# Attention across heads: expert rows added through PE and ScalarE, sums taken inside the exponentials, the choice of experts later in its slot

**Profiler page.** One profiled execution on the slowest core, in us unless ns is written; L12 is line 12 of the kernel. 1 busy time (PEld: TensorE's weight loads), 2 busy tenths in 40 slices (PEclk: granted clock), 3 DMA queues, 4 the chain that ended last, 5 costly groups with the idle time before them and its releaser, 6 DMA issues.

```text
span 1244.8 us, 29913 instructions
## 1 busy us (share of the span) xinstructions
PE 1003.1 (81%) x9560; PEld 783.8 (63%) x9561; DVE 743.3 (60%) x2063; ACT 699.2 (56%) x2111; POOL 756.1 (61%) x1120
## 2 busy tenths in 40 slices
PE   2799988989889951999995799888889715999991
PEld 0455555555555531999995477666667615999990
DVE  1477778787778831444444486977768641444444
ACT  1377777867767740655553566656565422555550
POOL 6755457657657233555554778799977562655561
PEclk9999999999999975999998599888897856999995
DMA  7200000000000006667664100000000036766757
GB/s 241 99 2 2 2 6 14 11 10 15 13 12 17 10 22 137 170 192 197 188 194 117 35 18 17 18 18 18 14 16 13 22 69 148 200 190 193 198 166 203
DMA packets 97455, 100.41 MB, mean 81 GB/s; under 512 B 13504, under 2 KB 67448, under 8 KB 97222
## 3 DMA queue, kind: packets, MB, share of 16 engines
q1 hardware_dynamic: 79942, 78.41, 23.1%
q0 software_dynamic: 9728, 16.95, 4.2%
q10 hardware_dynamic: 7680, 3.70, 1.5%
HBM read 76.72 MB, written 25.41 MB: 82 GB/s over the span
## 4 chain that ended last, share of the span: by engine, by line
PE 48%; POOL 18%; issue 14%; DVE 11%; ACT 5%; DMA 3%; POOLq 1%; SPq 0%; ACTq 0%; DVEq 0%
PE bank L954 9%; POOL rows_out L753 7%; PE bank L798 6%; PE bank L809 5%; PE bank L1335 4%; PE bank L1296 3%; PE bank L1256 3%; POOL rows_in L616 3%; PE bank L1251 2%; PE bank L1277 2%; DVE NMP L1491 2%; POOL SETTLE L752 2%; ACT bank L1013 1%; PE bank L936 1%; DMA PT<-rows_out 1%
## 5 line engine op out<-in xcount | busy, mean ns | idle before, releaser
L774 ACT ACTIVATE QT<-bank,B 128x128 f32<-128x128 f32 x704 | 201.4, 368 | 201.0 <-PE bank L798 200.2
L753 POOL DMA_INDIRECT rows_out<-Y,XI x176 | 174.7, 993 | 90.5 <-POOL SETTLE L752 76.3
L1434 ACT ACTIVATE PT<-bank 128x512 f32<-128x512 f32 x320 | 187.8, 602 | 68.8 <-PE bank L1277 68.5
L798 PE MATMUL bank<-XIT,PT 128*128 128x128 f32 x1408 | 191.5, 280 | 6.8 <-issue 6.8
L809 PE MATMUL bank<-W,QT 128*128 x1408 | 186.4, 275 | 1.3 <-ACT QT L774 1.3
L798 PEld LDWEIGHTS bank<-XIT,PT 128*128 128x128 f32 x1408 | 174.7, 195 | 10.1 <-issue 9.4
L895 POOL TENSOR_TENSOR PT<-PT 128x512 f32<-128x512 f32 x128 | 157.5, 1261 | 37.2 <-ACT PT L997 36.9
L809 PEld LDWEIGHTS bank<-W,QT 128*128 128x128 f32 x1408 | 171.5, 192 | 1.7 <-issue 1.6
L616 POOL DMA_INDIRECT rows_in<-XG,POS x128 | 126.8, 991 | 46.8 <-issue 35.3
L1296 PE MATMUL bank<-KT,QT 48*128 48x384 bf16 (+3 forms) x512 | 124.0, 314 | 5.1 <-DVE NMP L1487 2.1
L1489 DVE TENSOR_REDUCE PX<-bank 128x4 f32<-128x512 f32 x128 | 88.1, 691 | 63.2 <-PE bank L1277 62.4
(11 more groups left out here) (197 smaller groups left out, 2097.1 us busy)
## 6 DMA issues: line engine op xcount, KB each, us to landing
PT<-in_w_dram SPq DMA_DIRECT2D x176, 256.0 KB
XI<-rows_in SPq DMA_DIRECT2D x176, 65.0 KB
W<-in_w2pack_dram SPq DMA_DIRECT2D x4, 1536.0 KB, 13.5
PT<-rows_out SPq DMA_DIRECT2D x24, 256.0 KB, 3.5
rows_out<-Y,XI POOLq DMA_INDIRECT x176, 3.3
X<-in_h_dram SPq DMA_DIRECT2D x8, 256.0 KB, 4.8
rows_in<-XG,POS POOLq DMA_INDIRECT x128, 2.4
PT<-rows_out ACTq DMA_DIRECT2D x8, 256.0 KB, 5.9
```

The costliest lines, as they stand in the source:

```text
L753: pool.indirect_dma_start(out=rows_out, out_offset=bass.IndirectOffsetOnAxis(ap=XI_I[:, u, D + 1:D + 2], axis=0), in_=Y[:, u % 4, :], in_o ...
L774: a = act.activation(HT[:, u % 2, c, :], psH[u % 2][:, c * P:(c + 1) * P], ACT.Gelu, bias=B1[:, bass.ds(e * FC + c, 1)])
L798: mm = pe.matmul(psH[u % 2][:, c * P:(c + 1) * P], W1[:, u, c * P:(c + 1) * P], XIT[:, u % 2, :], start=True, stop=True)
L1434: act.activation(PT[:, m % PT_SLOTS, :], psB[m % 2][:, :], ACT.Exp, scale=float(D) ** -0.5).then_inc(exp_done, 1)
```

**Timings so far.**

| what | before |
|---|---|
| median of 3 runs, us | 1248.7 (1243.5 to 1250.8) |
| profiled execution: its own time, us | 1246.57 |
| profiled execution: span, us | 1244.8 |
| mean granted TensorE clock | 0.909 of full |
| busy share PE / VectorE / ScalarE / GpSimd | 81% / 60% / 56% / 61% |
| third stage, about | 690 to 1000 us |
| one tile there, without the choice (728.08 to 735.39) | 7.3 us |
| four tiles there, with the choice (841.43 to 878.81) | 37.4 us |
| busy in those four tiles: PE / VectorE / ScalarE / GpSimd | 31.7 / 30.6 / 23.5 / 33.9 us |

**Reference program.**

```python
x = L0_attn_a_h
x = x + _L0_attn_a_ref(_layernorm(x), Wqvk, Wo)          # causal, 16 heads of 8
x = x + _L0_ffn_ref(_layernorm(x), ...)                  # 24 experts, best 2 per token
x = x + _L0_attn_b_ref(_layernorm(x), Wq, bq, Wdown, bdown, Wup, bup, Wout, bout)
x = x + _L0_ffn_ref(_layernorm(x), ...)

# _L0_attn_b_ref: 16 heads of one token against 16 heads of the same token
att = jnp.einsum('bthd,btgd->bthg', q, k) / jnp.sqrt(jnp.float32(Dh))
att = jax.nn.softmax(att, axis=-1)
out = jnp.einsum('bthg,btgd->bthd', att, v)
return out.reshape(B, T, D) @ Wout + bout

# _L0_ffn_ref, its end
out = jnp.einsum('bse,besd->bsd', combine, y)
return out + x
```

**Change tried.** In the third stage:

- From the third group on, the addition of the two experts' rows to X moves from GpSimd to PE and ScalarE: PE runs three 128x512 matmuls with the identity (`gather`), ScalarE copies the result into X (`gathered`), both at the end of the last slot of a group.
- Each of the 16 exponentials of a tile gets `accum_out`, and VectorE's reduction into ASUM goes.
- Adding EPS and negating the mean move from GpSimd to VectorE (`add_eps`), and so does `keep_more`; GpSimd keeps the power and the product behind it (`power`). It takes the power of the route ahead of the numbers.
- VectorE's first two steps of the choice (`route_top` 0 and 1) no longer stand between its sums and its maximum, but behind its weighted values, later in the same slot.

```diff
@@ -246,7 +251,7 @@
         AMX = sb("AMX", [P, 2, H])
         spent_qs = QS[:, :, :, :].rearrange("p r t c -> p (r t c)").bitcast(F32)
         PROD2 = [x.rearrange("p (g h d) -> p g h d", g=H, h=H) for x in (weights[:, 16 * FF:20 * FF], spent_qs)]
-        ASUM = sb("ASUM", [P, H])
+        ASUM = sb("ASUM", [P, 2, H])
         ARS = sb("ARS", [P, 2, H])
         BWV = spent_o[:, 4 * D:6 * D].rearrange("p (a d) -> p a d", a=2)
         BWVT = spent_o[:, 6 * D:8 * D].rearrange("p (a t) -> p a t", a=2)
@@ -294,6 +298,7 @@
         psXI, psH, psY = banks[0:2], banks[2:4], banks[4:6]
 
         psP, psF, psS = banks[0:2], banks[2], banks[4:6]
+        psY2 = psS[1][:, :].rearrange("p (t d) -> p t d", t=GT)
         EX = [banks[i][:, 0:H * H].rearrange("p (h g) -> p h g", h=H) for i in (3, 6)]
 
 
@@ -443,6 +448,29 @@
             group = slice(par * GT, (par + 1) * GT)
             deviation(pool, n, MEAN[:, group, :], RSD[:, group], SHIFT[:, group], f_var, f_pow, f_rstd)
 
+        def add_eps(dve, n, stats, var_done, done):
+
+            dve.wait_ge(var_done, n + 1)
+            dve.tensor_scalar(stats[:, :, 0], stats[:, :, 0], -1.0, None, ALU.mult)
+            dve.tensor_scalar(stats[:, :, 1], stats[:, :, 1], EPS, None, ALU.add).then_inc(done, 1)
+
+        def power(pool, n, stats, rsd, shift, eps_done, power_done, done):
+
+            pool.wait_ge(eps_done, n - GROUPS + 1)
+            pool.tensor_tensor(rsd, stats[:, :, 1], NHALF[:, :], ALU.pow).then_inc(power_done, 1)
+            pool.wait_ge(power_done, n - GROUPS + 1)
+            pool.tensor_tensor(shift, stats[:, :, 0], rsd, ALU.mult).then_inc(done, 1)
+
+        def group_power(pool, n, par):
+
+            group = slice(par * GT, (par + 1) * GT)
+            power(pool, n, MEAN[:, group, :], RSD[:, group], SHIFT[:, group], f_eps, bf_pow, f_rstd)
+
+        def route_power(pool, n):
+            wait(pool, r_xg, n)
+            wait(pool, r_xadd, n)
+            power(pool, n, MEG, RSG[:, :], SHG[:, :], r_eps, br_pow, r_rstd)
+
         def route_stats(dve, n, T0, i):
             if i == 0:
                 wait(dve, r_var, n)
@@ -586,11 +614,11 @@
             if i == 3:
                 dve.tensor_copy(POS[:, par, :, :], POSF[:, :, :]).then_inc(r_pos, 1)
 
-        def keep_more(pool, n):
-
-            wait(pool, r_xadd, n)
-            pool.wait_ge(r_rstd, n + 1)
-            pool.tensor_scalar(RSG1[:, :], RSG[:, :], 1.0, None, ALU.add).then_inc(r_more, 1)
+        def keep_more(dve, n):
+
+            wait(dve, r_xadd, n)
+            dve.wait_ge(r_rstd, n + 1)
+            dve.tensor_scalar(RSG1[:, :], RSG[:, :], 1.0, None, ALU.add).then_inc(r_more, 1)
 
         def keep_scaled(act, n, T0):
 
@@ -840,7 +868,7 @@
             wait(eng, f_done, n)
             eng.wait_ge(f_yc[ph][par], (g - par) * (32 // buffers) + 32)
             eng.tensor_tensor(y[:, 0], y[:, 0], y[:, 1], ALU.add).then_inc(f_ysum, 1)
-            eng.wait_ge(f_ysum, n + 1)
+            eng.wait_ge(f_ysum, 2 * ph + g + 1)
             eng.tensor_tensor(x, x, y[:, 0], ALU.add).then_inc(f_done, 1)
 
         def experts_dve(dve, ph):
@@ -898,24 +926,19 @@
             def slot(T, s, g):
                 if exists(T + 1):
                     products(T + 1, (s + 1) % RING)
-                if s % GT == 0:
-                    if 1 <= g + 1 < GROUPS:
-                        group_deviation(pool, GROUPS + g + 1, (g + 1) % 2)
-                    if routed(g - 2):
-                        route_numbers(pool, GROUPS + g - 2, g % 2, GT * (g - 2))
-                    if 2 <= g + 2 < GROUPS:
-                        combine(pool, 0, g + 2, g % 2)
+                if s % GT == 0 and 1 <= g + 1 < GROUPS:
+                    group_power(pool, GROUPS + g + 1, (g + 1) % 2)
+                if s % GT == 3 and routed(g - 1):
+                    route_power(pool, GROUPS + g - 1)
+                if s % GT == 0 and routed(g - 2):
+                    route_numbers(pool, GROUPS + g - 2, g % 2, GT * (g - 2))
                 if s % GT == 1 and routed(g - 3):
                     route_settle(pool, GROUPS + g - 3)
-                if s % GT == 3 and routed(g - 1):
-                    wait(pool, r_xadd, GROUPS + g - 1)
-                    route_deviation(pool, GROUPS + g - 1)
-                    keep_more(pool, GROUPS + g - 1)
                 if s % GT > 0 and routed(g - 3):
                     rows = (((0, 0), (0, 1), (1, 0)), ((1, 1), (2, 0), (2, 1)), ((3, 0), (3, 1)))[s % GT - 1]
                     route_send(pool, GROUPS + g - 3, (g - 3) % 2, rows)
 
-            group_deviation(pool, GROUPS, 0)
+            group_power(pool, GROUPS, 0)
             over_eights(slot)
 
         def attb_pe(pe):
@@ -950,10 +973,21 @@
                 if half == 0:
                     pe.wait_ge(b_p2, T + 1)
                     wait(pe, b_wv, T - 1)
+                    if s % GT == 3 and T // GT + 3 < GROUPS:
+                        pe.wait_ge(f_done, T // GT + 4)
                 for v in range(half * H // 2, (half + 1) * H // 2):
                     mm = pe.matmul(psS[s % 2][:, 0:D], IDF[:, :], PROD2[s % 2][:, v, :, :], start=(v == 0), stop=(v == H - 1))
                 if half == 1:
                     mm.then_inc(b_sum, 1)
+
+            def gather(m, T):
+
+                y = YC[:, 2 + m % 2]
+                pe.wait_ge(f_yc[0][m % 2], (m - m % 2) * 16 + 32)
+                wait(pe, b_wv, T - 1)
+                for i, rows in enumerate((y[:, 0], y[:, 1], tiles_at(X, GT * m, GT))):
+                    mm = pe.matmul(psY2, IDF[:, :], rows, start=(i == 0), stop=(i == 2))
+                mm.then_inc(f_gather, 1)
 
             def slot(T, s, g):
                 if s % GT == 0 and routed(g - 3):
@@ -976,6 +1010,8 @@
                     keys(T + 3, (s + 3) % RING)
                 if s % GT == 1 and routed(g - 2):
                     route_logits(pe, GROUPS + g - 2)
+                if s % GT == 3 and 2 <= g + 3 < GROUPS:
+                    gather(g + 3, T)
 
             over_eights(slot)
 
@@ -1007,11 +1043,18 @@
 
             def exps(T, s):
                 act.wait_ge(b_max, T + 1)
-                wait(act, b_red2, T - 1)
+                wait(act, b_rs, T - 1)
                 wait(act, b_p2, T - 1)
                 for h in range(H):
-                    a = act.activation(EX[s % 2][:, h, :], ATT[:, s % 2, h, :], ACT.Exp, bias=AMX[:, s % 2, h:h + 1])
+                    a = act.activation(EX[s % 2][:, h, :], ATT[:, s % 2, h, :], ACT.Exp, bias=AMX[:, s % 2, h:h + 1],
+                                       accum_out=ASUM[:, s % 2, h:h + 1])
                 a.then_inc(b_ex, 1)
+
+            def gathered(m):
+
+                act.wait_ge(f_gather, m - 1)
+                act.wait_ge(f_done, m)
+                act.activation(tiles_at(X, GT * m, GT), psY2, ACT.Copy).then_inc(f_done, 1)
 
             def slot(T, s, g):
                 if s % GT == 0 and routed(g - 3):
@@ -1038,6 +1081,8 @@
                         route_normalize(act, GROUPS + g - 2, g % 2, GT * (g - 2), t)
                 if s % GT == 1 and routed(g - 2):
                     route_second(act, GROUPS + g - 2, g % 2)
+                if s % GT == 3 and 2 <= g + 3 < GROUPS:
+                    gathered(g + 3)
 
             normalize(0, 0, 0)
             over_eights(slot)
@@ -1053,8 +1098,6 @@
                     dve.wait_ge(b_prod, 4 * (T + 1))
                     wait(dve, b_ex, T - 1)
                     dve.tensor_reduce(ATT[:, s % 2], PROD[:, s % 2], AX.X, ALU.add).then_inc(b_att, 1)
-                if s % GT == 2 and routed(g - 2):
-                    route_top(dve, GROUPS + g - 2, 0)
                 if exists(T):
                     dve.wait_ge(b_att, T + 1)
                     dve.tensor_reduce(AMX[:, s % 2, :], ATT[:, s % 2], AX.X, ALU.max, negate=True).then_inc(b_max, 1)
@@ -1063,16 +1106,12 @@
                     dve.tensor_tensor(tile_at(X, T - 3), tile_at(X, T - 3), psF[:, 0:D], ALU.add).then_inc(b_x, 1)
                 if exists(T - 1):
                     dve.wait_ge(b_ex, T)
-                    dve.tensor_reduce(ASUM[:, :], EX[V % 2], AX.X, ALU.add).then_inc(b_red2, 1)
                     wait(dve, b_sum, T - 2)
                     dve.tensor_tensor(PROD2[V % 2],
                                       EX[V % 2].rearrange("p h g -> p g h").unsqueeze(3).broadcast_to([P, H, H, HD]),
                                       VB[:, V].unsqueeze(2).broadcast_to([P, H, H, HD]), ALU.mult).then_inc(b_p2, 1)
-                    dve.wait_ge(b_red2, T)
                     wait(dve, b_wv, T - 2)
-                    dve.reciprocal(ARS[:, V % 2, :], ASUM[:, :]).then_inc(b_rs, 1)
-                if s % GT == 2 and routed(g - 2):
-                    route_top(dve, GROUPS + g - 2, 1)
+                    dve.reciprocal(ARS[:, V % 2, :], ASUM[:, V % 2, :]).then_inc(b_rs, 1)
                 if exists(T - 2):
                     dve.wait_ge(b_sum, T - 1)
                     dve.wait_ge(b_rs, T - 1)
```

(19 more changed lines are left out.)

**Effect.** The kernel now needs 3.7% more time.

The changed kernel takes 1297.2 us (median; 1287.6 to 1299.4) against 1248.6 us before. The ratio is 1.037, with a 95% interval of 1.034 to 1.040, so it is slower by 48.6 us. The forecast was 1300 us.

What follows compares the result with a forecast made beforehand. The prediction took ScalarE's list, with the waits on its own results, to bound each tile of the third stage. It summed 1248.7 - 27 (later choice) + 30 (gather) + 54 (sums) - 6 (slack) = 1300 us, range 1240 to 1335 us.

Steps and rivals of the forecast that it cites:

- ScalarE closes the loop: Third stage: ScalarE's exponentials, other work and wait for the queries make 7.2 us of a 7.3 us tile; lengthening them lengthens it.
- The sums inside: Third stage's exponentials: summing inside them costs ScalarE an estimated 1.7 us per tile, 54 us for 32 tiles, before slack.
- 6 us of slack: Third stage: some slack absorbs part of the 54 us for the sums inside the exponentials, taking off 6 us.
- The gather: Third stage: ScalarE is held about 5 us by PE's work and its own copy in each of six groups, costing 30 us.
- The later choice: Third stage: moving the choice behind the weighted values saves ScalarE's waits, about 4.5 us in six routed groups, 27 us.
- The way to the other side: Third stage: sums cost ScalarE nothing, gather fits existing waits, only 27 us gained: 1222 us; faster by over 0.5%: chance 0.17.

**Why the prediction was right, and where its terms were off.**

The main cause of the measured outcome: each of the 512 exponentials of the third stage got a readout of its sum, an instruction of 186 ns on ScalarE. It spreads the exponentials from 0.20 to 0.29 us apart, 1.5 us more for each of 32 tiles, on the engine whose list closes the loop of a slot (one slot of the software pipeline handles one tile). With these sums as the only change the kernel took 1290.2 us against 1245.5 us, a ratio of 1.035; with them taken out of the whole change it fell from 1297.2 to 1257.4 us, from a ratio of 1.037 to 1.010.

- **ScalarE closes the loop although it is the least busy of the four.** The forecast added up its exponentials (3.23 us), 1.8 us of other work and a wait of 2.2 us that hangs on its own copy, 7.2 us of a slot of 7.3 us, and said that what lengthens this list lengthens the tile. Right: of the 45.2 us by which the third stage shrank when the sums were taken out of the exponentials again, 42.9 us were busy time of ScalarE. VectorE, relieved of a reduction of 0.42 us in each tile, only waited longer: it was busy for 9.3 us less in a stage 45.2 us longer.
- **The sums inside, 54 us less 6 us of slack, 48 us.** The sizes were guessed between 0.8 and 3.0 us for a tile, at 1.7. The trace shows 1.5 us, or 48 us for 32 tiles. Measured, the cost was 45 us with the sums as the only change (47.1 us in the third stage), and in the whole change 40 us by the medians, 34 us by the ratios to the kernel before run beside each, and 45.2 us in the stage. That a guess between such wide bounds came so close is luck. The slack was there, but something else used it up: in the whole change ScalarE's wait for PE's transpose of the input tile got 11.5 us shorter, and its waits for the queries and for the gather 15.2 us longer, in a stage where TensorE's granted clock stood at 0.82 instead of 0.92. The forecast had no term for that.
- **The gather, 30 us.** The forecast had ScalarE held for about 5 us in each of six groups, by the second half of PE's sum, the keys, three wide matmuls and its own copy. With its copy of 0.6 us it was held for 6.3 us in the mean: it waited 5.7 us (34.0 us in all), at most 7.9 us. Since its wait for PE's transpose of the input tile got 10.8 us shorter, less than that was lost: with GpSimd adding the rows again the whole change was faster by 30 us (23 us by the ratios), and its third stage by 30.5 us. Right in mechanism, and near in size because two errors cancel.
- **The later choice, a gain of 27 us.** This step missed in size. Alone it gave 15 us. Its third stage got 18.9 us shorter, 3.2 us in a group instead of 4.5. The forecast put the two waits of ScalarE down to the logits, 1.8 us in each group for the maximum and 2.7 us for PE's transpose of the input tile. The first was right: it fell from 10.6 to 0.6 us in all. The second was over-priced: it came 23 times in the stage, and without the logits in the way it still came 21 times; it fell by 5.0 us, where 16 us were counted. The forecast also put the work of GpSimd off the loop. But GpSimd was busy for 33.9 us of a group of 37.4 us, and in the kernel with only the later choice its products and sends hold 42% of the chain of waits. That GpSimd capped the gain is likely, but not shown: with 7.4 us less work for it, and 8.3 us more for VectorE, the stage was only 1.3 us shorter.
- **The sum.** -27 + 30 + 54 - 6 = +51 us came to +48.6 us. Measured in parts: both costs together 76 us (forecast 78), and what was left of the change with both put back 29 us of gain (forecast 27). This last agreement is partly luck: the forecast placed all of the gain in the third stage, which got only 20.2 us shorter. In the third stage the terms were 45.2 and 30.5 us lost and 20.2 us gained, against 48, 30 and 27: these parts add up to 55.5 us, the forecast to 51 us, and the whole change lost 52.4 us there and 48.6 us in all. Part of the nearness is that a gain and a cost were both priced too high.
- **The way to the other side**, at 1222 us, asked that sums and gather cost nothing. The kernel with both put back shows about what that would have been, 1221.1 us, though only 20.2 us of its gain lie in the third stage, where the forecast placed it all.

**What to carry to other kernels.**

A busy share doesn't say who sets the pace: add up one engine's list for one slot together with the waits that hang on its own results, and compare the sum with the slot's length. A reduction folded into many short instructions pays its readout once for each of them; here it put 16 x 0.09 us on an engine in the loop to save one instruction of 0.42 us on an engine that had time. And before a wait is priced at its full length, count the slots in which it occurs, also where its supposed cause does not, and look at how busy the next engine is in that stretch: it may cap the gain.

**What the runs showed of the hardware.**

- An ACTIVATE of ScalarE with `accum_out` appears in the trace as two instructions, the second an ACTIVATION_READ_ACCUMULATOR of 186 ns. In a row of such pairs it adds 0.09 us to each step (0.29 against 0.20 us). The Trainium skill ("ScalarE: Activation LUTs", What ACT_TABLE_LOAD costs) says that back-to-back ACTIVATEs overlap by about 93 ns. An estimate by its formula for a tile of 128x16 is 293 ns for one exponential, and a step of 200 ns. The trace agrees with the step (0.20 us), but has 254 ns for the length, so an overlap of 54 ns.
- The readout overlaps its neighbours too: 0.19 us long, it lengthens the step by 0.09 us.
- The six wide matmuls of a gather took 2.84 us where the granted clock was 1.00 (in four of six groups), but 4.53 us from 872.0 us on, where it was 0.61 until 876.4 us. In that group ScalarE's wait reached 7.9 us. The clock had gone to 0.50, the 1.2 GHz level, by 869.0 us, while PE worked without a gap; its last wait before, at 865.8 us, was of 0.68 us. It was back at 1.00 by 876 us, after PE had worked on.
- After PE had waited 3.2 us for ScalarE, the stretch 882.8 to 886.2 us ran at a granted clock of 0.50, and the wait of ScalarE for the queries was 3.62 us, against 2.16 us in the slot before. Here PE's lower clock lengthened ScalarE's wait. That PE's own waits bring the lower clock about is not shown. Over the whole third stage the granted clock was 0.77 to 0.82 in the three kernels with the sums inside the exponentials, and 0.87 to 0.92 in the four without.
